# Idle products at the end of attention, a padding store moved forward, and loads and small steps moved between slots

### What does this kernel compute?

```python
def reference(x, Wq, Wk, Wv, Wo, bo, ln1_g, ..., w1, b1, w2, b2):
    # layer 0: x (16, 256, 128), 16 heads of 8
    scores = einsum('bhqd,bhkd->bhqk', q, k) / sqrt(8)
    attn = softmax(where(causal, -inf, scores))
    x = norm(x + (attn @ v) @ Wo + bo)
    # layer 1
    hn = norm(x) * ln1_g + ln1_b
    u = x + softmax(q k^T / sqrt(8)) v @ wo + bo1      # not causal
    hn2 = norm(u) * ln2_g + ln2_b
    idx = argmax(hn2 @ gate_w + gate_b)
    mid = relu(hn2 @ w1[idx] + b1[idx])                # 128 -> 512
    y = mid @ w2[idx] + b2[idx]                        # 512 -> 128
    return norm(x + u + y)
```

### What was edited?

- Three constants move steps of the slots: REST_AT, the unit at which VectorE forms the rest of Q and K (in layer-1 slots unit 2 becomes 1, in layer-0 slots unit 0 becomes 1); VectorE's normalise_y moves from unit 1 to 4, and GpSimd's third_qk from unit 4 to 3.
- SyncE loads the second layer's weights in slot 1 instead of -1, the small columns in slot 2 instead of 0, the other constants in slot 3 instead of 1; the waits for them move from slot 4 to slot 6. The residual's load is issued ahead of the store of x1 and of the load of the maxima.
- ScalarE's queue loads one expert in each of the slots 4 to 11, where it loaded two in each of the slots 0 to 3.
- The padding rows behind the last region are stored in slot 20 (B + 4) and not at the end of attention.
- TensorE gets idle products, whose results nobody reads: 7 in slot 32 behind the projection (after a wait for a reduced maximum), 7, 3 and 7 in slot 33, and 32 after the last rank. Each is 128 x 512 in bf16.
- In the experts' stage VectorE forms the statistics of one tile ahead of the inversion of the deviation of the tile before.

```diff
--- before.py
+++ after.py
@@ -51,7 +51,7 @@
 UNITS = (6, 8)
 MAX_TURN = (3, 2)
 V_TURN = (5, 4)
-REST_AT = (2, 0)
+REST_AT = (1, 1)
 O_TURN = (3, 2)
 LATE_O = (6, 4)
 EPS = 1e-5
@@ -439,6 +439,9 @@
 
                 sp.dma_start(w_out[:, 0], Wo).then_inc(out_in, 16)
                 sp.dma_start(bo_all[:, 0], bo.partition_broadcast(P)).then_inc(out_in, 16)
+
+            def load_second_weights():
+
                 for t, w in enumerate((wq, wk, wv)):
                     sp.dma_start(w_in[:, 1, t], w).then_inc(consts_in, 16)
                 sp.dma_start(w_out[:, 1], wo).then_inc(consts_in, 16)
@@ -471,16 +474,21 @@
                         clear_block_masks((n + 2) % AHEAD)
                 if n == -1:
                     load_out_consts()
-                if n == 0:
+                if n == 1:
+                    load_second_weights()
+                if n == 2:
                     load_columns()
-                if n == 1:
+                if n == 3:
                     load_other_consts()
+                if n == B + 4:
+                    hold(sp, consts_ready, CONST_STEPS)
+                    sp.dma_start(rows_dram[E * REGION:E * REGION + P], pad_rows[:]).then_inc(pads_out, 16)
+                if is_job(n):
+                    load_residual(i, par, n)
                 if is_job(n - 2) and layer_of(n - 2) == 0:
                     store_x1(i, par, n)
                 if is_job(n + 1):
                     load_max(i, par, n, 1, 0)
-                if is_job(n):
-                    load_residual(i, par, n)
                 if is_job(n + 3):
                     store_parts(i, par, n, 3)
                 if is_job(n + 1):
@@ -706,10 +714,10 @@
                                             start=(blk == 0), stop=(blk == BLK - 1), skip_group_check=True)
                 last.then_inc(ranked, 1)
 
-            def keep_busy(times):
+            def keep_busy(times, bank=ps_exp[0]):
 
                 for _ in range(times):
-                    nc.tensor.matmul(ps_exp[0][:], ident_b[:], shifted_b[:, 0:P].unsqueeze(1).to_broadcast([P, 4, P]),
+                    nc.tensor.matmul(bank[:], ident_b[:], shifted_b[:, 0:P].unsqueeze(1).to_broadcast([P, 4, P]),
                                      start=True, stop=True, skip_group_check=True)
 
             pe.wait_ge(consts_ready, IDENT_STEPS)
@@ -756,12 +764,21 @@
                         turn_oo(i, par, n)
                     if u == LATE_O[n <= B] + 1 and hf == 0 and is_job(n - 1):
                         project(i, par, n)
+                        if n == JOBS:
+                            pe.wait_ge(max_reduced, unit_base(JOBS, 1))
+                            keep_busy(7, ps_max[0])
                     if u in (3, 4) and hf == 1 and is_job(n + 4):
                         score_qk(i, par, n, u - 3)
                     if u == 6 and hf == 0 and is_job(n - 2) and layer_of(n - 2) == 1:
                         gate(i, par, n)
                     if u == 0 and hf == 0 and is_job(n - 3) and layer_of(n - 3) == 1:
                         rank(i, par, n)
+                        if n == JOBS + 1:
+                            keep_busy(7, ps_max[0])
+                    if u == 5 and hf == 0 and n == JOBS + 1:
+                        keep_busy(3, ps_max[0])
+                    if u == 6 and hf == 0 and n == JOBS + 1:
+                        keep_busy(7, ps_max[0])
 
             def slot(i, par, n):
                 if n == -2:
@@ -775,7 +792,7 @@
                     pe.wait_ge(biases_ready, 1)
                 if n == 1:
                     pe.wait_ge(out_in, 16 * 2)
-                if n == 4:
+                if n == 6:
                     pe.wait_ge(consts_in, 16 * N_CONSTS)
                     pe.wait_ge(consts_ready, CONST_STEPS)
                 step(i, par, n, 0)
@@ -783,6 +800,7 @@
 
             run_slots(slot)
             rank((JOBS + 2) // 2, 0, JOBS + 2)
+            keep_busy(32, ps_max[0])
 
 
             pe.wait_ge(slots_ready, B)
@@ -918,8 +936,8 @@
                 for u in range(8):
                     if is_job(n) and u < UNITS[layer_of(n)]:
                         exp_unit(i, par, n, hf, u)
-                    if u == 4 and 0 <= n < E // 2:
-                        load_expert(2 * n + hf)
+                    if u == 4 and hf == 0 and 4 <= n < 4 + E:
+                        load_expert(n - 4)
                     if u == MAX_TURN[n < B] and is_job(n + 1):
                         copy_max(i, par, n, 1, hf)
                     if u == 3 and hf == 0 and is_job(n + 3):
@@ -1196,7 +1214,7 @@
                     if hf == 0:
                         if u == REST_AT[n < B] and is_job(n + 3):
                             rest_qk(*at_slot(n - 1))
-                        if u == 1 and is_job(n - 2) and layer_of(n - 2) == 0:
+                        if u == 4 and is_job(n - 2) and layer_of(n - 2) == 0:
                             normalise_y(*at_slot(n - 1))
                         if u == LATE_O[n <= B] - 2 and is_job(n - 1):
                             invert_denominators(i, par, n, -1, 1)
@@ -1323,14 +1341,14 @@
             def expert_step(i, t):
                 if 0 <= t - 1 < TILES:
                     add_t(i, t - 1)
+                if 0 <= t - 1 < TILES:
+                    statistics_t(i, t - 1)
                 if 0 <= t - 2:
                     invert_t(i, t - 2)
                 if 0 <= t - 1 < TILES:
-                    statistics_t(i, t - 1)
+                    mean_var_t(i, t - 1)
                 if 0 <= t - 2:
                     out_t(i, t - 2)
-                if 0 <= t - 1 < TILES:
-                    mean_var_t(i, t - 1)
                 if t + 2 < TILES:
                     pick_expert(i, t + 2, 6 * i + t + 2)
 
@@ -1510,7 +1528,7 @@
                         mask_places(i, par, n)
                     if is_job(n) and layer_of(n) == 0 and u < UNITS[0]:
                         mask_unit(i, par, n, hf, u)
-                    if u == 4 and hf == 0 and is_job(n + 3):
+                    if u == 3 and hf == 0 and is_job(n + 3):
                         third_qk(i, par, n)
                     if u == 1 and hf == 1 and is_job(n):
                         add_bias(i, par, n)
@@ -1575,7 +1593,6 @@
         @block.sync
         def _(sp):
             pad_regions(sp, range(0, E, 2))
-            sp.dma_start(rows_dram[E * REGION:E * REGION + P], pad_rows[:]).then_inc(pads_out, 16)
             sp.wait_ge(plan_ready, 1)
             for p in range(2):
                 sp.wait_ge(rows_out[p], 16 * B)
```

### What does the profiler show before the change?

One profiled execution on the slowest core, in us unless ns is written; L12 is line 12 of the kernel. 1 busy time (PEld: TensorE's weight loads), 2 busy tenths in 40 slices (PEclk: granted clock), 3 DMA queues, 4 the chain that ended last, 5 costly groups with the idle time before them and its releaser, 6 DMA issues.

```text
span 620.9 us, 18854 instructions
## 1 busy us (share of the span) xinstructions
PE 544.1 (88%) x6051; PEld 334.1 (54%) x6052; DVE 468.3 (75%) x1352; ACT 423.3 (68%) x974; POOL 407.0 (66%) x899
## 2 busy tenths in 40 slices
PE   6998998999999998888999999999988952999992
PEld 3555555656666654444444444444444532999991
DVE  4777677887888878988888888888888443577772
ACT  2156565776777766677888888888877831888881
POOL 5346767878778877635566666666665562577773
PEclk9999798999999989999999999999999985999997
DMA  4889695665645655544555545555441104233220
GB/s 121 132 159 217 138 213 122 120 126 122 130 106 135 122 109 113 115 96 105 100 114 112 116 111 115 113 117 112 108 106 42 42 27 154 80 93 94 82 67 9
DMA packets 76794, 68.49 MB, mean 110 GB/s; under 512 B 11000, under 2 KB 67871, under 8 KB 76712
## 3 DMA queue, kind: packets, MB, share of 16 engines
q1 hardware_dynamic: 67784, 55.80, 43.0%
q10 hardware_dynamic: 6144, 5.27, 3.3%
q0 software_dynamic: 2784, 6.37, 2.9%
HBM read 44.26 MB, written 22.74 MB: 108 GB/s over the span
## 4 chain that ended last, share of the span: by engine, by line
PE 70%; DVE 13%; issue 6%; DMA 3%; POOL 2%; ACT 2%; SPq 2%; DVEq 0%; ACTq 0%; POOLq 0%
PE ps_max L528 16%; PE ps_acc L600 15%; DVE negmax L1015 7%; PE ps_x L650 5%; PE ps_max L807 4%; PE ps_acc L819 3%; PE ps_acc L674 3%; PE ps_mv L621 3%; PE ps_max L536 3%; PE ps_exp L567 2%; DVE rest L1028 2%; PE ps_exp L712 2%; PE ps_mv L819 2%; PE ps_exp L807 2%; PE ps_acc L660 2%
## 5 line engine op out<-in xcount | busy, mean ns | idle before, releaser
L1015 DVE TENSOR_REDUCE negmax<-ps_max 128x2 f32<-128x512 f32 (+1 forms) x448 | 301.0, 680 | 80.2 <-PE ps_max L536 48.8
L845 ACT ACTIVATE probs<-ps_exp 128x512 f32<-128x512 f32 x448 | 255.3, 594 | 89.6 <-PE ps_exp L567 84.2
L528 PE MATMUL ps_max<-qk_ops 61*128 61x256 bf16 (+1 forms) x1024 | 165.4, 262 | 27.3 <-DVE negmax L1015 19.4
L567 PE MATMUL ps_exp<-qk_ops 64*128 64x256 bf16 (+1 forms) x1024 | 161.5, 262 | 0.9 <-ACT probs L845 0.6
L600 PE MATMUL ps_acc<-probs,v_aug 128*32 128x256 f32 (+1 forms) x2048 | 125.6, 362 | 4.1 <-POOL probs L1352 3.9
L528 PEld LDWEIGHTS ps_max<-qk_ops 61*128 61x128 bf16 x1024 | 61.2, 95 | 109.6 <-DVE negmax L1015 53.6
L1352 POOL TENSOR_SCALAR_AFFINE_SELECT probs<-probs 128x256 f32<-128x256 f32 (+1 forms) x192 | 90.2, 482 | 30.1 <-ACT probs L845 29.1
L600 PEld LDWEIGHTS ps_acc<-probs,v_aug 128*32 128x32 f32 x2048 | 53.3, 110 | 51.9 <-issue 17.3
L1377 POOL TENSOR_TENSOR parts<-rest,parts 128x512 bf16<-128x512 f32 x32 | 37.1, 1158 | 42.9 <-ACT parts L893 42.9
L567 PEld LDWEIGHTS ps_exp<-qk_ops 64*128 64x128 bf16 x1024 | 61.6, 95 | 5.5 <-ACT probs L845 4.0
L536 PE MATMUL ps_max<-causal_g,shifted_b 64*128 64x128 bf16 (+1 forms) x384 | 60.6, 238 | 0.0
(11 more groups left out here) (147 smaller groups left out, 928.9 us busy)
## 6 DMA issues: line engine op xcount, KB each, us to landing
parts_dram<-parts SPq DMA_DIRECT2D x32, 384.0 KB, 3.3
qk_ops<-parts_dram SPq DMA_DIRECT2D x64, 192.0 KB
qk_ops<-parts_dram SPq DMA_DIRECT2D x64, 128.0 KB
trow<-rows_dram SPq DMA_DIRECT2D x39, 130.0 KB, 2.1
qk_ops<-parts_dram SPq DMA_DIRECT2D x64, 64.0 KB
x_dram<-yn SPq DMA_DIRECT2D x16, 131.0 KB, 4.8
xin<-x_dram SPq DMA_DIRECT2D x16, 131.0 KB, 2.5
xin<-in_L_attn_x_dram SPq DMA_DIRECT2D x16, 128.0 KB, 3.2
```

Of the source, the lines that this page charges most:

```text
L528: last = nc.tensor.matmul(bank[:, a * nk:(a + 1) * nk], q_ops[at:at + MAX_ROWS, r, h, blk * P:(blk + 1) * P], k_ops[at:at + MAX_ROWS, r, h ...
L567: last = nc.tensor.matmul(bank[:, w * nq:(w + 1) * nq], k_ops[at:end, r, h, kb * P:(kb + 1) * P], q_ops[at:end, r, h, q0:S], start=(w == 0 ...
L845: nc.scalar.activation(probs[:, hf, u], ps_exp[u % 2][:], ACT.Exp, scale=SCALE).then_inc(exp_done, 1)
L1015: nc.vector.tensor_reduce(dst, src, AX.X, ALU.max, negate=True).then_inc(max_reduced, 1)
```

### How long did it take before?

| what | value |
|---|---|
| time, median of 3 (lowest to highest) | 621.69 us (621.56 to 623.56) |
| the profiled execution: time, span | 623.0 us, 620.9 us |
| TensorE busy | 544.1 us, 88% of the span |
| VectorE, ScalarE, GpSimd busy | 75%, 68%, 66% |
| granted TensorE clock, mean | 0.962 of full |
| chain that ended last | TensorE 70%, VectorE 13%, issue 6%, DMA 3% |

### Faster or slower?

Faster: a run takes 2.4% less time than it did.

The changed kernel takes 606.9 us (605.1 to 607.3), the kernel before 621.6 us: a ratio of 0.9756, 95% interval 0.9722 to 0.979. The forecast was 614.7 us with a range down to 609.5, so the direction was right and the gain of 14.7 us is twice the 7.0 us forecast. The profiled execution has a span of 604.7 us against 620.9 us; the one of the kernel before, at 623.0 us, is 1.4 us above its median, so the two profiles lie a little further apart than the medians.

What follows compares the result with a forecast made beforehand. TensorE was taken to bound the first layer, busy 19.45 of 20 us at full clock. Gains of 4.5 + 0.9 + 1.0 + 0.6 = 7.0 us take 621.7 to 614.7 us, range 609.5 to 620.0 us.

Steps and rivals of the forecast that it cites:

- The moved rest and third parts I take as neutral: Attention slots: moving the rest of Q and K and the third parts was taken to change nothing, 0 us.
- 4.5 us for the earlier residual and the spread expert loads: First layer, 60:69 and 92:100: of 8.9 us lost to standstill and lower clock, 4.5 us taken as gained.
- The turn, 0.9 + 1.0 + 0.6 = 2.5 us: Turn to the experts and first tiles: gains from full clock and from one padding store fewer at the end.
- the 1.0 us: First tiles, 524:530, clock 0.50: of 2.9 us at stake, 1.0 us counted as gained.
- the 0.6: End of attention, where the chain waits for padding stores: one store fewer there saves about 0.6 us.
- the 0.9: Turn, 506:512, TensorE's chained products at clock 0.50: full clock would take 0.9 us off.
- The new order of the statistics gives nothing: Experts' stage, 540:600, TensorE busy 57.94 of 60 us: the new order of the statistics gains nothing.
- The strongest way to a slower time: Idle products run 13.7 us past first tile's arrival, dips move to slots 4 to 11, maxima held up: about 624 us; slower 0.06.

### Why the prediction had the direction right and half the size

The forecast was 614.7 us; the kernel went from 621.6 to 606.9 us.

**The main cause.** Attention became 16.4 us shorter between the two profiles (464.5 to 448.1 us from its first to its last exponential). It did so mostly because a few small steps of VectorE, and one load in SyncE's queue, no longer hold up TensorE in each slot. With the moved steps (the rest of Q and K, the normalisation of y, the third part on GpSimd) alone put back, the kernel took 618.9 us, so 12.0 of the 14.7 us hang on them. With the residual's load alone put back behind the store, it took 616.4 us: 9.5 us hang on that line. These overlap: in layer 0 the moved steps pay only if the residual no longer queues behind the store that waits for the normalisation. With all the loads put back, and the steps moved, the kernel took 617.3 us, so neither half of the change gives more than 4.3 us by itself.

**"The moved rest and third parts I take as neutral": this step failed, and it is the largest miss.** The prediction had TensorE as the bound of the first layer, busy 19.45 of 20 us, and gave no other reason for setting these moves to nothing. But the path went through VectorE inside each slot:

- Layer 1. TensorE's transpose of the rows waits for the rest of Q and K: 0.41 us of idle time in every steady slot. One unit earlier on VectorE, the wait is gone and a slot is 14.95 us instead of 15.41. With that alone put back the kernel took 614.6 us, 7.7 us more.
- Layer 0. The normalisation of y, 0.60 us in unit 1, stood between two maxima, and TensorE waited 0.56 us a slot for the second. The prediction did not price this move at all. With it alone put back the kernel took 613.0 us, 6.1 us more, with undisturbed slots of 13.25 us instead of 12.8. In that profile the clock also fell to half for 3.4 us in each of two later slots in which the wait was longer, at some 1.5 us a fall.

The two together make 13.8 us, more than the 12.0 us of all moved steps, so they don't simply add; the rest in layer 0 and the third part were not put back alone. Both waits could have been read from the profile before: the page's costliest groups give 19.4 us of idle time ahead of the products that score the maxima, released by the maxima, and the transpose's own instructions show 12.0 us of idle time in 24 records, put down to "issue". The Trainium skill says in its page "TensorE: Matmul & The Clock Gate", section "Step-by-step: what each phase is for", that matmuls stay in program order and only weight loads are pulled ahead. The trace agrees with this: the transpose that waited 0.41 us delayed the slot by 0.46 us, with all else of the slot queued behind it.

**4.5 us for the earlier residual and the spread expert loads: about right for that half alone, but its two parts were taken as one, and what they do together with the moved steps was missed.** With the steps put back, so that only the loads' half acted, the time was 2.7 us below the kernel before, and attention between the two profiles 5.3 us shorter, 7.8 us less in slots 1 to 5, of which 2.7 us were given back in slots 0 and 6 to 12. With the loads' half put back, so that only the steps acted, attention was 6.8 us shorter. Together they gave 16.4 us, not 12.1. The coupling is SyncE's queue. The later normalisation makes the store of x1 later; the residual was queued behind that store, and GpSimd's masks wait behind the residual's addition. With all loads put back, the residual was issued 7.0 to 7.8 us into the slot, where the kernel before has 3.7, GpSimd waited 0.8 to 1.8 us for it in every slot from 6 to 12, and these slots, free of expert loads, were still 13.0 to 13.9 us long. With only the weights and experts put back and the residual left ahead, it was issued 0.1 to 1.0 us into the slot, GpSimd waited at most 0.1 us, the slots were 12.74 us, all seven of them, and the kernel took 610.0 us instead of 617.3. So the traffic of the expert loads, which filled the DMA engines (share 1.01 in 60:69 there, with TensorE at full clock), is worth some 3 us by the times, and the residual's place in the queue, once the steps are moved, 9.5 us in one test and 7.3 us in the other. In these stretches the clock, too, was a consequence: between 60 and 120 us it fell for 10.2 us in the kernel before and again for 10.2 us with all loads put back, and in none of the profiles in which only the residual or only the weights and experts were put back.

**The turn, 0.9 + 1.0 + 0.6 = 2.5 us, for a full clock before and in the first tiles and for one padding store less at the end: two terms are of about the right size, the 1.0 us is not borne out, and the times show none of it.** The padding store written early: from the copy of the regions' ends (base_i on VectorE) to the first tile's transpose it is now 9.8 us where it was 10.5, so 0.7 us for the 0.6. No run put the store back alone, and among the profiles that have it early this stretch is 9.6 to 10.4 us long, so the size is uncertain. The idle products: the clock is 1.00 through the turn, the 32 last ones take 7.07 us, and they end 3.6 us before the first tile, as said. From the last exponential to that copy the kernel takes 12.25 us, where it took 12.86 before and 13.36 with only the idle products left out: 0.6 to 1.1 us for the 0.9. That did not come every time, though: in two other profiles with these products the clock still fell for 3.4 us in this stretch, and it took 13.17 us. In the tiles the clock falls 1.5 us after they have begun and is back after 3.4 us. The kernel before had 6.0 us at half clock there, but with only the idle products left out it was 4.5 us, and the tiles took 0.2 us more: 0.2 us for the 1.0. The Trainium skill, in "TensorE: Matmul & The Clock Gate", section "Wait — 56ns, not 53.3ns?", gives 215.7 ns from start to start of warm products of 512 columns, and 426.7 ns for cold ones. The trace agrees with the first: 7.07 us for 32 is 221 ns each, the last one's drain included. Without the idle products the kernel took 606.6 us, which can't be told from 606.9.

**"The new order of the statistics gives nothing": wrong, it costs.** With the old order put back the kernel took 604.0 us, 2.9 us less; the intervals of the two overlap, but the profiles agree with it. Tiles are 2.17 us apart in the new order and 2.10 in the old; over 39 tiles that is 2.7 us. In 60 us of the stage TensorE was busy 96.6% of the time before and 95.3% after, so the stage that "keeps TensorE busy" was still sensitive to VectorE's order. VectorE's five steps for a tile took 1.33 us in the new order and 1.04 us in the old. How that lengthens the whole cycle by 0.07 us was not isolated.

**The strongest way to a slower time**, idle products that run into the first tile at half clock, did not happen; nor did the expert loads carry the dips into slots 4 to 11. Some slots up to the twelfth are 0.6 to 1.7 us longer than the clean 12.8 us, but the clock stayed at full.

### What carries over to other kernels?

In this software pipeline, where the bottleneck engine was over 90% busy, the few tenths of a microsecond that it waited in every slot were worth at least as much as the dips that stand out in the profile. So list its waits in one steady slot, and ask of each which single instruction stands ahead of the releaser in that engine's queue. A step that is moved later moves everything that waits in order behind its consumers, queues of DMA issues too, so move an independent load ahead of the one that waits before judging the step. And a reordering in a stage that is 97% busy need not be free: compare how many products the stage completes in a fixed stretch.

### What did the runs show of the hardware that was not expected?

- A DMA share of 1.01 in 60:69, with the weights and experts loaded early as before but the residual ahead in the queue, went with a clock of 1.00 and TensorE busy 7.46 of 9 us. With the same loads and the residual behind the store, the clock fell to 0.50 for 10.2 us from 92.2 on, and slots 1 to 5 took 73.4 us instead of 66.6. What hurt was one transfer that came late, more than the traffic.
- Keeping the clock up for some 20 us around the turn (1.00 instead of 0.50) was worth 1.3 us between two profiles and nothing that the times resolve. In 6 of these us, in the kernel before, TensorE was busy for only 1.98 us, so most of the turn was not TensorE's work.
- On VectorE the same five steps for a tile took 1.04 us in one order and 1.33 us in another.
